# Attention with a routed FFN on one core: scatters of routed rows without a wait for the batch's maxima

**Profiler page.** The page is one execution under the profiler, slowest core; times in us unless marked ns, Lnnn a source line. Parts: engine busy times, 40 slices in busy tenths (PEclk is TensorE's granted clock), DMA queues, the critical chain, the costliest instruction groups (busy, mean ns, idle before and its releaser), DMA issues.

```text
span 422.5 us, 12435 instructions
## 1 busy us (share of the span) xinstructions
PE 330.2 (78%) x3727; PEld 266.3 (63%) x3727; DVE 266.1 (63%) x834; ACT 226.1 (54%) x549; POOL 234.7 (56%) x355
## 2 busy tenths in 40 slices
PE   7356979989788797788765995795599999898950
PEld 2123556766556565565544895785599999898950
DVE  8467999998787878676543563442376454457533
ACT  2221668878578777665452562442256666565630
POOL 7876152326666756455265576765555556545550
PEclk9755699999989999988685999886789999999995
DMA  4776526664625353110026545443456666689806
GB/s 138 160 214 219 149 82 183 128 185 133 196 65 164 98 154 107 35 52 29 23 76 183 155 151 153 125 127 104 140 147 191 202 203 190 201 268 293 298 22 223
DMA packets 57119, 63.00 MB, mean 149 GB/s; under 512 B 14109, under 2 KB 40116, under 8 KB 56896
## 3 DMA queue, kind: packets, MB, share of 16 engines
q1 hardware_dynamic: 49392, 49.16, 40.2%
q0 software_dynamic: 4320, 8.47, 5.8%
q10 hardware_dynamic: 3344, 4.59, 3.5%
HBM read 37.65 MB, written 11.88 MB: 117 GB/s over the span
## 4 chain that ended last, share of the span: by engine, by line
PE 51%; DVE 18%; issue 7%; DMA 7%; another core or an unknown queue 7%; ACT 4%; SPq 3%; POOL 1%; DVEq 0%; ACTq 0%; POOLq 0%
PE smax L1147 15%; PE sexp L1156 13%; DVE shift L1331 8%; PE tail L1067 5%; PE smax L1023 4%; SPq L420 2%; DMA stacks<-result_d 2%; PE heads L1110 2%; PE feed L1008 1%; PE sexp L1031 1%; DMA key_terms_d<-probs 1%; DMA xs<-x_dram 1%; PE heads L1077 1%; DMA stacks<-query_terms_d 1%
## 5 line engine op out<-in xcount | busy, mean ns | idle before, releaser
L1147 PE MATMUL smax<-xq,w_ring 128*128 128x128 f32 x568 | 84.3, 295 | 23.2 <-issue 11.6
L1331 DVE TENSOR_REDUCE shift<-smax 128x4 f32<-128x512 f32 x128 | 85.2, 683 | 17.9 <-PE smax L1023 13.9
L1147 PEld LDWEIGHTS smax<-xq,w_ring 128*128 128x128 f32 x568 | 74.7, 205 | 27.8 <-issue 26.7
L850 ACT ACTIVATE probs<-sexp 128x512 f32<-128x512 f32 x128 | 72.9, 599 | 32.3 <-PE sexp L1031 25.0
L674 POOL DMA_INDIRECT dispatch_d<-rows_out,row_i x64 | 62.9, 982 | 47.5 <-DVE shift L1331 18.4
L764 POOL DMA_INDIRECT result_d<-y_out,stacks x71 | 71.0, 1000 | 31.0 <-issue 28.9
L1156 PE MATMUL sexp<-w_sb,ctx_m 128*128 x568 | 79.6, 286 | 2.0 <-ACT ctx_m L887 1.9
L1682 DVE TENSOR_TENSOR ctx<-smax,b_cols 128x512 f32<-128x512 f32 x71 | 49.0, 690 | 44.5 <-PE smax L1147 23.1
L1156 PEld LDWEIGHTS sexp<-w_sb,ctx_m 128*128 128x128 f32 x568 | 73.0, 201 | 3.5 <-issue 3.2
L1023 PE MATMUL smax<-stacks 64*128 64x128 bf16 x512 | 47.6, 232 | 19.9 <-DVE shift L1331 15.9
L887 ACT ACTIVATE ctx_m<-ctx 128x512 f32<-128x512 f32 x71 | 44.7, 630 | 34.3 <-DVE ctx L1682 24.1
(11 more groups left out here) (215 smaller groups left out, 517.4 us busy)
## 6 DMA issues: line engine op xcount, KB each, us to landing
w_ring<-w_t_dram SPq DMA_DIRECT2D x71, 256.0 KB
stacks<-kpart SPq DMA_DIRECT2D x48, 128.0 KB
stacks<-qpart SPq DMA_DIRECT2D x42, 128.0 KB
stacks<-dispatch_d SPq DMA_DIRECT2D x71, 65.0 KB
stacks<-result_d ACTq DMA_DIRECT2D x13, 256.0 KB, 4.5
ctx<-ctx_t_dram SPq DMA_DIRECT2D x8, 256.0 KB, 2.9
w_sb<-w_t_dram SPq DMA_DIRECT2D x8, 256.0 KB
out_dram<-xs SPq DMA_DIRECT2D x8, 256.0 KB
```

The source lines that it names most:

```text
L850: nc.scalar.activation(dst, sexp[hp][:], ACT.Exp).then_inc(exp_done, 1)
L1147: last = nc.tensor.matmul(up_ps[i][:, c * P:(c + 1) * P], w1_ring[t % WRING][:, c * P:(c + 1) * P], xg_t[i], start=True, stop=True)
L1331: nc.vector.tensor_reduce(shift4[n % 2][:, hp, 0, 4 * m:4 * m + 4], smax[hp][:], AX.X, ALU.max, negate=True).then_inc(max_taken, 1)
```

**Timings so far.**

| what | value |
|---|---|
| time, median of 3 | 425.95 us (422.63 to 427.72) |
| profiled execution: its own time, span | 424.45 us, 422.5 us |
| granted TensorE clock, mean | 0.886 |
| busy: PE, PEld, DVE, ACT, POOL | 330.2, 266.3, 266.1, 226.1, 234.7 us |
| the 128 reductions of scores (L1331) start from, to | 25.4 us, 195.4 us |
| the 64 scatters to `dispatch_d` (L674) start from, to | 102.7 us, 301.2 us |
| DVE busy in 125 to 146, 146 to 167, 167 to 188 us | 16.67, 16.99, 16.34 of 21 us |
| POOL busy in the same stretches | 13.74, 13.35, 11.54 of 21 us |

**Computes.**

```python
# B=32 batches, 128 queries and keys each, C=128, 16 heads of 8; 8 experts, top 2, F=512
def xattn(x_q, x_kv, mask, Wq, Wkv, Wc):
    q, (k, v) = heads(x_q @ Wq.T), split_heads(x_kv @ Wkv.T)
    scores = einsum('bhqd,bhkd->bhqk', q, k) / sqrt(8)
    att = softmax(where(mask, scores, -1e9))
    return merge_heads(einsum('bhqk,bhkd->bhqd', att, v)) @ Wc.T

def ffn(x, router_w, w1, b1, w2, b2):
    logits = einsum('td,ed->te', xf, router_w)
    top_vals, top_idx = top_k(logits, 2)
    probs = softmax(top_vals)
    for e in range(8):
        w = sum(where(top_idx == e, probs, 0.0), axis=-1)
        h = gelu(xf @ w1[e].T + b1[e])            # erf form
        out = out + w[:, None] * (h @ w2[e].T + b2[e])
    return out

x = x + xattn(layernorm(x), ctx, ...)
x = x + ffn(layernorm(x), ...)
```

**Patch.** GpSimd no longer waits before each scatter for a count of the running batch's maxima (or, in slots 32 to 34, of the exponentials of the batch three back). What is left ahead of a round's first scatter is `send_ready` (row numbers, row places, normed rows and their copy), and ahead of the others nothing but GpSimd's own order and the waits of the work that stands between them. The number of scatters of each slot is as before, and so is all other work.

```diff
-            def pace(s, u):
-
-                if s < BATCH:
-                    pool.wait_ge(max_taken, UNITS * s + u)
-                elif s - LAG < BATCH:
-                    pool.wait_ge(exp_done, UNITS * (s - LAG) + u)
-
...
                 for r, count in SEND_COUNT.get(s, ()):
                     if sent[r] == 0:
                         send_ready(r)
-                    for n in range(count):
-                        pace(s, {1: (3,), 2: (1, 3), 3: (1, 2, 3), 4: (1, 2, 3, 4)}[count][n])
+                    for _ in range(count):
                         send_row(r, sent[r])
                         sent[r] += 1
```

**Predicted.** Attention was taken as bound by VectorE, TensorE and ScalarE handing buffers over, not by GpSimd; a direct gain near zero and about 3.5 us of extra stalls gave 429.5 us, 8 times in 10 between 422.5 and 438 us.

**Effect.** Slower: a run takes 1.4% more time than it did.

| | before | after |
|---|---|---|
| median, 26 runs each | 425.96 us (420.06 to 430.64) | 432.61 us (425.37 to 438.84) |
| ratio after / before | | 1.0142, 95% interval 1.0099 to 1.0184 |
| profiled execution: span | 422.5 us | 427.0 us |
| reductions of scores start from, to | 25.4, 195.4 us (170.0) | 25.1, 198.4 us (173.3) |

The kernel became slower by 1.4%, about 6.0 us (0.0142 x 425.96). In the two profiled executions the spans differ by 4.5 us, of which 3.3 us have built up by the start of the last reduction.

What follows compares the result with a forecast made beforehand.

Steps and rivals of the forecast that it cites:

- That nothing is won directly: Attention slots from the sixteenth on: GpSimd's idle time before scatters is off the path, so a direct gain near zero.
- That the scatters of slots 16 and 17 form runs of four of about 5 us: Slot 16's one scatter and slot 17's three go back to back, about 5 us, where they were spread over 6 to 7.
- That such a run holds up the others until GpSimd pauses: In attention, PE, DVE and ACT all stand still in stalls ending 0.7 to 1.0 us after a run's last scatter.
- three stalls: Stalls of 3.78, 2.85 and 4.42 us in the chain of waits before the change, with no releaser in the profile.
- The size of the cost: Four bursts of four and two or three more scatters near the end: 1.5 x 3 - 1 = about 3.5 us.
- That the kernel before pauses by itself when the maxima stop coming: In attention, the paced form pauses when maxima stop coming; the new form doesn't until four scatters are out.
- That the engines wait for something they fetch: In the attention stalls of 2.85 to 4.42 us, something the three engines fetch is held up until GpSimd pauses.

**Why the prediction was right in direction and low in size.**

**The main cause.** The waits for the maxima kept GpSimd's scatters apart, and without them four scatters of slots 16 and 17 of a round go back to back, 1.27 us from one to the next. While such a run goes on, TensorE, VectorE and ScalarE get much less done, VectorE at times nothing, and they are back at full work about 0.8 to 1.3 us after its end. The changed kernel measured 1.0142 of the kernel before (1.0099 to 1.0184). With the waits still gone, but about 1 us of small GpSimd work ahead of the scatters of slots 17 and 18, it measured 1.0017 (0.9972 to 1.0063); with the waits kept at the scatters of slots 16 and 17 alone 0.9958 (0.9883 to 1.0033). So the cost is the lost distance between these scatters, and no other part of the change.

**That nothing is won directly: right.** The prediction held that GpSimd's idle time before scatters is off the path. It fell from 47.5 to 33.5 us, and the kernel got slower.

**That the scatters of slots 16 and 17 form runs of four of about 5 us: right.** In one round they start at 155.82, 157.13, 158.40 and 159.67 us.

**That such a run holds up the others until GpSimd pauses: right in kind.** It was read from three stalls that ended 0.7 to 1.0 us after a run of scatters, which is no proof. The reading that all three engines stand still in these stalls was too strong. These are stretches inside the three stalls, in the kernel before (stretch, its length, busy us (x instructions) of PE, PEld, DVE, ACT, POOL, granted clock, DMA share, GB/s):

```profile
112.40:116.00 3.60, 1.98 (x22) 1.21 (x22) 1.99 (x10) 0.00 (x0) 2.37 (x3) 1.00 0.69 215
...
173.30:175.70 2.40, 0.99 (x11) 0.42 (x12) 0.00 (x0) 0.01 (x1) 1.13 (x2) 1.00 0.19 61
198.00:202.40 4.40, 2.52 (x28) 1.24 (x20) 0.00 (x0) 0.56 (x1) 3.20 (x4) 0.82 0.16 54
```

TensorE worked in all three, and VectorE in the first of them for 1.99 of 3.6 us. They were slowed and stopped in part. Sixteen extra scatters, four in a row, in slots where the kernel had none, gave the proof: 1.0601 (1.0545 to 1.0658), with VectorE standing still for 4.23 us in the first of them and going on 0.81 us after its last scatter. Sixteen GpSimd subtractions of like length at the same places measured 1.0206, and sixteen plain stores of the same bytes 0.9988. So it is neither GpSimd being occupied, for the most part, nor transfers made by GpSimd as such, but the scatter with row numbers, which takes GpSimd 0.96 us against 0.54 us for a plain store; the row numbers and that longer time weren't tested apart. With rows of 8 bytes in place of 520 it still measured 1.0444, so most of it isn't data moving.

**The size of the cost: too low.** This is the step that missed. The prediction counted long stalls only: 1.5 more of 3 us, less 1 us for one shortened, 3.5 us in all. The change cost about 6.0 us (1.0142 of 425.96 us). In the chain of waits of the two profiled executions the long stalls stayed four in number, 12.8 us together before and 14.6 us after. What the count left out are short stops of TensorE in the middle of its matmuls: six gaps of 0.99 to 1.13 us, 6.4 us together, where the kernel before had none above 0.60 us. (Times in the two chains can't simply be subtracted, as other work on the chain moves too.) In 24 us, the first 6 us from the slot-16 scatter of each of the four rounds, VectorE was busy 14.47 us against 17.87 us before, ScalarE 8.92 against 13.69 and TensorE 14.74 against 17.03. The direction was forecast for a reason that held; that the sum came within 3 us of the measured cost is in part luck, as its extra long stalls were not what the cost was made of.

The four rounds did not pay alike. From the first reduction in a round's slot 15 to the one four slots later, the profiled execution after took 1.2 us less in round 0, 2.3 and 3.6 us more in rounds 1 and 2, and 0.1 us more in round 3. The runs of three scatters in slot 15 went back to back before the change too. Yet in rounds 1 and 2 the chain stalled at them for 3.15 and 2.83 us after the change, against gaps of at most 0.42 us before. Why the same run is nearly free at one time and costs 3 us at another is open.

**That the kernel before pauses by itself when the maxima stop coming: half right.** The waits do set scatters apart while VectorE runs. But when GpSimd comes late to them, several counts are there at once: with sixteen extra scatters behind such waits, the last three of the first run followed at 0.30 us, and the kernel took 437.52 us against 423.93 us.

**That the engines wait for something they fetch: open.** TensorE stops within a run of matmuls that have no wait between them. With the extra scatters, VectorE waited 4.23 us although the matmuls before it had ended. So both the start of instructions and the passing of signals could be what is held up. The Trainium skill, in "Runtime: NRT & Kernel Launch", section "Instruction fetch mechanics", says that the instructions of an engine are refilled in blocks of 16 KiB over a DMA queue of its own; the profile's two instruction queues moved 0.54 MB in 33 packets and 0.25 MB in 30, the first of them about 16 KB each. No row shows when an engine ran out, so this can't be told from held-up signals. The Trainium skill, in "SBUF — State Buffer", section "Who interferes with whom", has the port pair that VectorE and GpSimd share as the only cause of contention in SBUF between engines. That doesn't explain this case: TensorE and ScalarE are held up as well, beside scatters (3.18 us of ScalarE's work in 12 us) and not beside compute on GpSimd (11.02 us).

**What to carry to other kernels.**

Where GpSimd scatters with row numbers while other engines are at work, try keeping the scatters apart, by other GpSimd work or by a pause, even where row numbers and GpSimd are free; a burst can be paid by all engines. The pause has a price of its own where GpSimd's work is needed soon: sixteen extra scatters with a pause ahead of each still measured 1.0288. To find such a cost, look in the timeline for engines that start again within a tenth of a microsecond of each other, with no releaser or "issue" as the reason, and see what ended about a microsecond before. A wait that looks useless may be worth its distance: put a pause of fixed length in its place before taking it away.

**What the runs showed of the hardware.**

- Indirect scatters of 128 rows, four back to back, kept VectorE down to 3.86 us of work in 12 us (two such runs, 6 us each), ScalarE to 3.18 us and TensorE to 6.63 us; sixteen of them cost 25.8 us, more than the 16 us that they took GpSimd.
- The cost hardly follows the bytes: rows of 520 bytes 1.0601, rows of 8 bytes 1.0444.
- Plain stores of the same 128 rows from the same queue took GpSimd 0.54 us each against 0.96 us, and cost nothing that could be measured (0.9988, 0.9916 to 1.0060).
- The granted clock went down too: in 62.7 to 100 us it was 0.82 with the extra scatters back to back and 1.00 in the kernel before. Of the two levels, 1.2 and 2.4 GHz, TensorE thus ran part of that stretch at the lower one, after the first run of scatters had held it up (3.54 us of matmuls in 6 us). Not all of it is due to the scatters: in 57 to 62.7 us, ahead of the first of them, the clock was 0.71 in that execution and 1.00 in the kernel before. In the change under study this didn't show: 0.97 in 100 to 205 us against 0.94 before.
